# Three classes of products summed by transposes alone instead of an addition and half as many transposes

## The diff under test

The additions are gone. Classes 1, 2 and 4 are now summed like classes 0, 3 and 5: 32 transposes instead of 16, 8 in each of the four slots from the second behind the class's end, and they wait for the multiplication itself. The last of them stands in the same slot as before. Per tile that is 3 additions fewer on VectorE and 48 transposes more on TensorE.

```diff
-HALVED = (1, 2, 4)
...
-        slots = [end + 4] if k == 6 else [end + 3, end + 4, end + 5] if k in HALVED else [end + 2 + i for i in range(4)]
-        count = 8 if k == 6 else 16 if k in HALVED else 32
+        slots = [end + 4] if k == 6 else [end + 2 + i for i in range(4)]
+        count = 8 if k == 6 else EMB
...
-                    if k in HALVED:
-                        pe.wait_ge(added, len(HALVED) * t + HALVED_BEFORE[k] + 1)
-                    else:
-                        pe.wait_ge(multiplied, SLOTS * t + CLASS_END[k] + 1)
+                    pe.wait_ge(multiplied, SLOTS * t + CLASS_END[k] + 1)
...
-            def add(n):
-                k = CLASS_OF[n % SLOTS]
-                dve.wait_ge(multiplied, n + 1)
-                halves = prod[:, BUF_OF[k]].rearrange("p (h e) k -> p h (e k)", h=2)
-                tt(halves[:, 0], halves[:, 0], halves[:, 1], ALU.add).then_inc(added, 1)
...
-                    s = n % SLOTS
-                    if CLASS_OF[s] in HALVED and s == CLASS_END[CLASS_OF[s]]:
-                        add(n)
```

More of the change, by code:

```diff
@@ L133, in sums_at @@
     return out
-HALVED_BEFORE = [sum(h < k for h in HALVED) for k in range(CLASSES)]
 HELD_BEFORE = [4 - CLASSES, 5 - CLASSES, 0, 1, 2, 3, 6 - CLASSES]
@@ L194, in build @@
         multiplied = sem("multiplied")
-        added = sem("added")
         z_summed = sem("z_summed")
```

## The computation

```python
e = jnp.stack([tbl_f[ids[:, f]] for f in range(40)], axis=1)   # 2048 x 40 x 32
vi, vj = e[:, _I_IDX, :], e[:, _J_IDX, :]                      # the 780 pairs
z = jnp.einsum('bke,kef,bkf->bk', vi, W, vj)                   # 2048 x 780
h = jnp.concatenate([z, dense_ctx], axis=1)
h = jnp.maximum(h @ W_top1 + b_top1, 0.0)                      # 796 x 512
h = jnp.maximum(h @ W_top2 + b_top2, 0.0)                      # 512 x 256
y = h @ W_top3                                                 # 256 x 1
```

## Where the time went without the edit

| | before |
|---|---|
| median of 3 runs | 925.47 us |
| profiled execution, its own time | 926.89 us |
| its span | 925.1 us |
| granted TensorE clock, mean | 0.937 |
| TensorE matmul busy | 702.8 us (76%), 4512 instructions |
| VectorE busy | 632.3 us (68%), 569 instructions |
| ScalarE busy | 265.0 us (29%) |
| GpSimd busy | 674.4 us (73%) |
| chain of waits that ended last | GpSimd gathers 71%, issue 21%, TensorE 4%, DMA 2%, VectorE 1% |
| last gather lands | 874.7 us |

### Its profile

One profiled execution on the slowest core, in us unless ns is written; L12 is line 12 of the kernel. 1 busy time (PEld: TensorE's weight loads), 2 busy tenths in 40 slices (PEclk: granted clock), 3 DMA queues, 4 the chain that ended last, 5 costly groups with the idle time before them and its releaser, 6 DMA issues.

```text
span 925.1 us, 11745 instructions
## 1 busy us (share of the span) xinstructions
PE 702.8 (76%) x4512; PEld 603.3 (65%) x4512; DVE 632.3 (68%) x569; ACT 265.0 (29%) x530; POOL 674.4 (73%) x644
## 2 busy tenths in 40 slices
PE   0156878987689885987669775897759986697777
PEld 0135667876578765876568664786648875686666
DVE  2489786867758595776748676585956768486780
ACT  2543413232221423322132322213232321333201
POOL 6877777777777777777777777777777778777500
PEclk9977989999899998999989998999989999899999
DMA  6784512112111211121121121212111221211100
GB/s 175 181 203 115 160 25 47 35 36 48 35 37 24 47 35 39 39 41 37 23 48 35 37 43 27 49 24 47 36 36 36 47 37 22 48 35 37 33 12 1
DMA packets 70135, 47.94 MB, mean 52 GB/s; under 512 B 15032, under 2 KB 66496, under 8 KB 69952
## 3 DMA queue, kind: packets, MB, share of 16 engines
q1 hardware_dynamic: 49024, 36.59, 15.5%
q0 software_dynamic: 20480, 10.53, 8.5%
q10 hardware_dynamic: 576, 0.07, 0.1%
HBM read 26.15 MB, written 0.01 MB: 28 GB/s over the span
## 4 chain that ended last, share of the span: by engine, by line
POOL 71%; issue 21%; PE 4%; DMA 2%; DVE 1%; ACT 1%; POOLq 0%; ACTq 0%; DVEq 0%
POOL raw L260 71%; DMA raw<-tbl_d,ids_sb 2%; PE h_ps L334 1%; PE z_ps L313 1%; DVE prod L510 1%; PE a_ps L293 1%; PE h_ps L343 0%; DMA ids_sb<-ids_d 0%; PE t_ps L276 0%; ACT vt L404 0%; ACT et L395 0%; DVE hl L480 0%; ACT hl L386 0%; ACT h_sb L428 0%; DVE prod L524 0%
## 5 line engine op out<-in xcount | busy, mean ns | idle before, releaser
L260 POOL DMA_INDIRECT raw<-tbl_d,ids_sb x640 | 674.1, 1053 | 198.6 <-issue 193.9
L293 PE MATMUL a_ps<-w_sb,et 128*128 128x512 f32 (+4 forms) x1152 | 318.2, 387 | 59.4 <-DVE prod L504 30.5
L510 DVE TENSOR_TENSOR prod<-a_ps,vt 128x1024 f32<-128x1024 f32 x256 | 305.9, 1220 | 80.3 <-PE a_ps L293 57.7
L313 PE MATMUL z_ps<-id_sb,prod 128*128 128x128 f32 (+1 forms) x2304 | 322.0, 281 | 0.0
L313 PEld LDWEIGHTS z_ps<-id_sb,prod 128*128 128x128 f32 (+1 forms) x2304 | 278.5, 144 | 31.8 <-issue 3.9
L293 PEld LDWEIGHTS a_ps<-w_sb,et 128*128 128x128 f32 x1152 | 183.5, 203 | 96.5 <-DVE prod L504 41.6
L276 PE MATMUL t_ps<-id_sb,hl 128*128 128x128 f32 x320 | 59.4, 315 | 158.1 <-DVE hl L480 93.4
L386 ACT ACTIVATE hl<-raw 128x256 fp32r<-128x256 f32 x80 | 33.3, 416 | 485.1 <-DMA raw<-tbl_d,ids_sb 485.1
L504 DVE TENSOR_TENSOR prod<-a_ps,vt 128x896 f32<-128x896 f32 (+1 forms) x128 | 144.5, 1153 | 35.9 <-PE a_ps L293 33.3
L276 PEld LDWEIGHTS t_ps<-id_sb,hl 128*128 128x128 f32 x320 | 39.0, 157 | 174.1 <-DVE hl L480 154.2
L480 DVE TENSOR_TENSOR hl<-raw,hl 128x256 fp32r<-128x256 f32 x80 | 33.8, 422 | 130.6 <-ACT hl L386 130.5
(11 more groups left out here) (20 smaller groups left out, 123.4 us busy)
## 6 DMA issues: line engine op xcount, KB each, us to landing
et<-et SPq DMA_DIRECT2D x160, 128.0 KB, 2.6
w_sb<-w_d SPq DMA_DIRECT2D x80, 128.0 KB, 3.2
raw<-tbl_d,ids_sb POOLq DMA_INDIRECT x640, 2.4
w_sb<-w_d SPq DMA_DIRECT2D x20, 112.0 KB, 2.8
w_sb<-w_top_d SPq DMA_DIRECT2D x1, 1792.0 KB, 8.8
w_sb<-w_top_d SPq DMA_DIRECT2D x1, 512.0 KB, 10.4
ids_sb<-ids_d SPq DMA_DIRECT2D x1, 320.0 KB, 3.2
zt<-dense_d SPq DMA_DIRECT2D x8, 16.0 KB
```

The costliest lines, as they stand in the source:

```text
L260: pool.indirect_dma_start(out=raw[:, t % 2, f, :], out_offset=None, in_=tables[f], in_offset=bass.IndirectOffsetOnAxis(ap=ids_sb[:, t, f:f ...
L293: last = mm(a_ps[:, n % 2, column:column + width], et[:, ET_BUF[j // GROUP], j % GROUP, :].bitcast(F32R), w_sb[:, at:at + width].bitcast(F ...
L313: last = mm(z_ps[0:rows, bank, k % 4, :], of, id_sb[:], is_transpose=True, start=e == 0, stop=e == count - 1, skip_group_check=True)
L510: last = tt(prod[:, BUF_OF[k], :, column:column + 32].rearrange("p e (j i) -> p j e i", j=2), a.rearrange("p (j e i) -> p j e i", j=2, e=EMB),
```

## Forecast, written ahead of the run

The prediction took GpSimd's unbroken row of gathers, 868 of 925.1 us, as the bound. Its sum was 925.5 - 63 (shorter row) + 3 (overruns) = 865 us, range 854 to 884.

## On the chip

The edit saved 6.8% of the run time.

The changed kernel takes 863.57 us (median of 8 runs, 861.82 to 865.22) against 926.46 us (8 runs) of the kernel before: ratio 0.9319, 95% interval 0.9305 to 0.9334. It is faster by 6.8%, or 62.9 us. The profiled execution has a span of 862.4 us, 62.7 us less than before.

What follows compares the result with a forecast made beforehand.

Steps and rivals of the forecast that it cites:

- a coincidence: Rival on GpSimd's row: long gathers and adds only coincide, gathers stay at 868 us, kernel takes 932 us; chance of slower 0.05.
- Its remark that the other engines did nothing different meanwhile: During the two long gathers of 2.69 and 1.97 us, engines other than VectorE were said to be no different.
- The hold-up per addition: GpSimd's row of gathers: each VectorE add lengthens a gather by 1.38 us; 46 fewer shorten the row by 63 us.
- TensorE's added load: TensorE: 768 more transposes at 0.14 us each add 107 us, raising its busy time from 702.8 to 810 us.
- 49.6 us: TensorE's forecast load per tile in the steady part, just fitting beside 50 us of gathers per tile.
- The allowance of 3 us for overruns: Tiles with the top layers may overrun on TensorE and the next catch up; 3 us allowed for such losses.
- Behind the last gather: After the row's end: three adds (6.9 us) leave VectorE, 48 transposes (6.7 us) come to TensorE; net nothing.

## Afterwards

### Why the time fell, and where the prediction was off

**The main cause.** The kernel is bound by a row of 640 gathers that GpSimd issues one behind the other, and each addition lengthened one of them. An undisturbed gather takes 0.94 to 0.95 us; of the 48 additions of the kernel before, 46 had a gather beneath them of 1.9 to 3.0 us, on average 1.34 us longer than an undisturbed one. The other two came when all gathers were done. Without the additions the gathers took 613.4 us instead of 674.1 us, and the last ended at 813.0 us instead of 873.2 us: 60.2 of the 62.7 us. This is shown, not only argued. With an operation of the same size (2.29 us, both inputs in SBUF, the maximum of half of the terms with itself) put back and all new transposes kept, the kernel took 928.9 us and the gathers 676.0 us. With 117 us of VectorE work put in instead that reads one input from PSUM (multiplications done twice, 1.22 us each), the gathers took 613.8 us and the kernel 870.38 us. Nor is it the length of one operation. As the weights are loaded, VectorE's subtractions of 1.22 us with both inputs in SBUF stretch gathers to as much as 1.99 us; the multiplications of 1.22 us with one input in PSUM stretch none. In the changed kernel every gather of 1.0 us or more, but for the very first, ends 0.8 us behind a subtraction of two SBUF inputs.

The Trainium skill, "SBUF — State Buffer", section "Who interferes with whom", states that a VectorE instruction with two SBUF inputs contends with a GpSimd instruction that reads SBUF, and that one with at most one SBUF input, outside the 2-port modes, does not. Both halves agree with these two runs (676.0 against 613.8 us of gathers). That the gather reads its indices from SBUF fits it; no run here changed where they lie.

**What held in the prediction.** It read the bound from the gathers' busy time and the pauses between them, took the long gathers as caused by the additions and not as a coincidence, and counted 46 of them. Its remark that the other engines did nothing different meanwhile was not in the rows it named; what rules out a coincidence is the run with the operation put back. Its 865 us stand against 863.57 us. It priced the additions by what they did to another engine: their own 110 us of VectorE time were worth little, since the 117 us put in by the PSUM experiment cost 6.8 us.

**The hold-up per addition: 63 us forecast, 60.2 us measured.** The 1.38 us per addition came from a few gathers of one tile. The whole trace has 1.34 us, from 0.95 to 2.07 us, according to how the addition lies against the gathers' 1.25 us beat; the difference of the row's end is 1.31 us for each of 46.

**TensorE's added load: 107 us forecast, 52.5 us measured (702.8 to 755.3 us).** This was the badly sized term. The prediction divided the busy time of the group by its count, 322.0 / 2304 = 0.14 us. But transposes in a row overlap: in the kernel before, 5 in a row take 0.71 us and 8 in a row 1.03 to 1.04 us, so one more costs 0.11 us.

```profile
605.32 0.71 PE L313 MATMUL z_ps<-id_sb,prod 128*128 128x128 f32 x5
...
618.36 1.03 PE L313 MATMUL z_ps<-id_sb,prod 128*120 128x128 f32 x8
```

The group grew by 87.2 us (0.114 us each), not by 107. Beside it the 1152 multiplications by the matrices fell from 318.2 to 309.9 us, which goes with the clock: from 110 us to the end of the row the granted clock was 0.97, where it had been 0.94 before. Two smaller groups fell by 6.1 us together. The remaining 20 us is added overlap between the groups: the five largest add up to 848.8 us before and 921.6 us after, while TensorE's busy time, which counts a moment once, went from 702.8 to 755.3 us. From 200 to 800 us TensorE was busy for 559.4 us, 46.6 us in each 50 us of a tile, where 49.6 us were forecast, a figure whose working the prediction doesn't give.

**The allowance of 3 us for overruns: nothing of the kind is seen.** With additions and added transposes both left out, and with them half of the terms of three classes, the kernel took 861.49 us, so the 768 transposes cost about 2 us, and in the profiles 1.8 us of it stand behind the last gather and none in waits of the gathers.

**Behind the last gather: 0 forecast, 2.5 us saved.** The prediction set 6.9 us of additions against 6.7 us of transposes as if both lay on the path. But only two additions stood there, at 878.10 and 889.86 us; the third, at 870.09 us, was the one that stretched the last gather. And there VectorE was the busier engine before (18.7 us of the 20 us from 870 to 890 us, TensorE 14.6 us), and TensorE waited 6.6 us for VectorE's multiplications, where it waits for none of them in the changed kernel. So the transposes went partly into these gaps: TensorE's busy time in that stretch rose by only 3.4 us (41.1 to 44.5 us).

So errors of opposite sign nearly cancelled: 2.8 us too much gain in the row, 5.5 us too little elsewhere (2.5 behind the last gather, 3 of allowance). That the sum came within 2 us was partly luck.

### What to carry to other kernels

When the row that bounds a kernel consists of equal instructions, compare their durations one by one: a mean of 1053 ns over instructions of 940 ns hides another engine's hand, and the timeline beside it names whose. Where GpSimd's gathers are the bound, an operation of VectorE with two inputs in SBUF lengthens the gather that starts under it, the more the longer the operation is (here 1.34 us on average for one of 2.29 us, up to 1.05 us for 1.22 us, up to 0.23 us for 0.42 us), whatever VectorE's own load, while one with an input in PSUM cost them nothing here; work on an engine that follows the gathers (here 60 us of transposes on TensorE for 2 us) can be the cheaper way. Price an instruction that is added to a row by the difference between a row of 5 and one of 8, not by busy time over count.

### What the runs showed that I had not expected

A stretched gather ends a fixed time behind the operation that held it. In all 46 cases of the kernel before, and in all 46 of the run with the operation put back, it is 0.81 to 0.83 us from the end of the operation to the end of the gather. It looks as if such a gather had done only 0.12 us of its work (0.94 - 0.82) when it was stopped; the traces don't show what it does in that time.

A gather that starts just ahead of the operation is not held at all. In the kernel before, a gather started at 608.52 us and the addition at 608.62 us, and the gather took its 0.95 us; the next one, at 609.77, took 1.97 us. Of the 46 additions beside the gathers, 44 began while a gather was already running, one of them 0.01 us behind its start, and none of these gathers took more than 0.96 us. So an addition of 2.29 us stretches one gather and not two, since the next does not start before the stretched one ends. The short subtraction of two SBUF inputs (0.41 to 0.43 us, once per group of fields) does the same on its scale: with it at 607.37 us in the run with the operation put back, the gather at 607.56 took 1.04 us.

The share of TensorE in the chain of waits (39% in the changed kernel, 9% with 16 transposes per class) changed far more than the time (863.57 to 861.49 us). Where two engines keep nearly the same pace, the chain may run through either.

TensorE's clock went with how often it waited for ScalarE, and not with its load. In the changed kernel's timeline, behind a wait of 5.59 us, eight transposes took 1.91 us, at about half the speed of the usual 1.03 us. The granted clock was 0.50 from 636.3 to 641.0 us, the lower of its two levels (1.2 GHz), and 1.00 (2.4 GHz) from 642.4 us on. Rows of that stretch:

```profile
636.36 1.09 PE L272 MATMUL t_ps<-id_sb,hl 128*128 128x128 f32 x4 [5.59 <-ACT et L388]
637.10 1.20 PE L289 MATMUL a_ps<-w_sb,et 128*128 128x512 f32 x2
638.10 1.91 PE L306 MATMUL z_ps<-id_sb,prod 128*128 128x128 f32 x8
...
642.38 1.03 PE L306 MATMUL z_ps<-id_sb,prod 128*128 128x128 f32 x8
```

Waits of this kind (TensorE idle until ScalarE has copied the transposed fields) came 12 times in the kernel before, 11 times without additions and added transposes, 8 times in the changed kernel, 7 times with the operation put back and twice in the run whose multiplications were partly done twice. The mean granted clock of these five was 0.937, 0.948, 0.96, 0.967 and 0.99, in the same order, while TensorE's busy share was 76%, 81%, 88%, 82% and 87%. The totals of these waits (64.6, 46.6, 44.1, 56.4 and 10.7 us) follow that order but for the fourth. That the waits set the clock is read from this order and from the rows above; no run isolated it.
